# Dots 3-2-3 and sums 2-4-2 of gathered quarters, shorter norms, and a lookup by rank

## The edit

Quarters of the group before are dotted 2, 3, 3 in the dense, first and second gathered step before, and 3, 2, 3 after. They are summed 2, 3, 3 before and 2, 4, 2 after: the sum of the last quarter (n = 7) moves to the next dense step, together with its scaling (`late`), and the sums of n = 1 and 2 move a step later than their dots. The gelu of a step's first quarter goes behind the square of the attention scores. In the norm the half is multiplied in with the epsilon, and the integer shift becomes a multiplication by -0.5, two instructions fewer. In the lookup of the chosen pairs the 64 x 20 comparisons are cut to what each rank can reach: 3 ranks x 14 and 4 ranks x 19 per head, and rank 0 is copied. The closing part works five quarters in place of six.

```diff
-RSQRT_SEED = 1597463007.0
+RANKS = [(k0, k1, 1 + max(n for n, (a, b) in enumerate(PAIRS) if (a + 1) * (b + 1) <= k1)) for k0, k1 in ((1, 4), (4, K))]
+RSQRT_SEED = float(0x5f3759df - (1 << 22) - (1 << 31))
...
-        def quarters(i, j):
-
-            if j == 0:
-                return [(tile(i - 1, 0), 0, 2), (tile(i - 1, 0), 0, 3), (tile(i - 1, 1), 1, 0)]
-            return [(tile(i - 1, 1), 1, q) for q in (1, 2, 3)]
-
-        def quarters_dense(i):
-
-            return [(tile(i - 1, 0), 0, 0), (tile(i - 1, 0), 0, 1), None]
-
-        LAST = [(tile(GROUPS - 2, 0), 0, q) for q in (2, 3)] + [(tile(GROUPS - 2, 1), 1, q) for q in range(QUARTERS)]
+        def quarter(i, n):
+
+            return tile(i - 1, n // QUARTERS), n // QUARTERS, n % QUARTERS
+
+
+        def dotted(i, j):
+            return [quarter(i, 3), quarter(i, 4), None] if j == 0 else [quarter(i, n) for n in (5, 6, 7)]
+
+        def dotted_dense(i):
+            return [quarter(i, n) for n in (0, 1, 2)]
+
+
+        def summed(i, j):
+            return [quarter(i, n) for n in (1, 2, 3, 4)] if j == 0 else [None, quarter(i, 5), quarter(i, 6), None]
+
+        def summed_dense(i):
+            return [None, quarter(i - 1, 7) if i > 0 else None, quarter(i, 0), None]
+
+        LAST = [quarter(GROUPS - 1, n) for n in range(3, 2 * QUARTERS)]
...
-                if three[0]:
-                    gelu(three[0][0], three[0][2])
...
                 ins.then_inc(s_sq, 1)
+                if three[0]:
+                    gelu(three[0][0], three[0][2])
+                if late:
+                    scale_up(late[0], late[2])
                 work(0)
...
-                if dense is None and three[2]:
+                if dense is not None:
                     scale_up(three[2][0], three[2][2])
-                    work(7)
+                work(7)
...
-                link(nc.vector.tensor_scalar(yt[:], mv[:, 1:2], EPS, None, ALU.add))
-                link(nc.vector.tensor_scalar(bits[:], yt[:].bitcast(I32), 1, None, ALU.logical_shift_right))
-                nc.vector.tensor_scalar(y[:].bitcast(I32), bits[:], -1.0, RSQRT_SEED, ALU.mult, ALU.add)
-                link(nc.vector.tensor_scalar(hv[:], yt[:], -0.5, None, ALU.mult))
+
+                link(nc.vector.tensor_scalar(hv[:], mv[:, 1:2], EPS, 0.5, ALU.add, ALU.mult))
+                link(nc.vector.tensor_scalar(y[:].bitcast(I32), hv[:].bitcast(I32), -0.5, RSQRT_SEED, ALU.mult, ALU.add))
...
-                link(nc.vector.tensor_tensor(hit[:], best_f[:].unsqueeze(2).to_broadcast([P, NK, NC]),
-                                             number[:, 0:NC].unsqueeze(1).to_broadcast([P, NK, NC]), ALU.is_equal))
                 hits = hit[:].rearrange("p (h k) n -> p h k n", k=K)
-                link(nc.vector.tensor_tensor(hits, hits, cand[:, 1, :, :].unsqueeze(2).to_broadcast([P, PH, K, NC]),
-                                             ALU.mult))
-                link(nc.vector.tensor_reduce(best_f[:], hit[:], AX_X, ALU.add))
+                places = best_f[:].rearrange("p (h k) -> p h k", k=K)
+                spans = [(hits[:, :, k0:k1, 1:n1], places[:, :, k0:k1], slice(1, n1), [P, PH, k1 - k0, n1 - 1])
+                         for k0, k1, n1 in RANKS]
+                for part, place, n, shape in spans:
+                    last = nc.vector.tensor_tensor(
+                        part, place.unsqueeze(3).to_broadcast(shape),
+                        number[:, n].unsqueeze(1).unsqueeze(1).to_broadcast(shape), ALU.is_equal)
+                link(last)
+                for part, place, n, shape in spans:
+                    last = nc.vector.tensor_tensor(part, part, cand[:, 1, :, n].unsqueeze(2).to_broadcast(shape),
+                                                   ALU.mult)
+                link(last)
+                for part, place, n, shape in spans:
+                    nc.vector.tensor_reduce(place, part, AX_X, ALU.add)
+                link(nc.vector.tensor_copy(places[:, :, 0:1], cand[:, 1, :, 0:1]))
...
                 if patch == 0:
                     fold_bias()
+                if four[0]:
+                    sum_up(*four[0])
                 work(0)
...
-                if three[2]:
-                    sum_up(*three[2])
+                if four[3]:
+                    sum_up(*four[3])
+                if dense == GROUPS - 1:
+                    for n in (1, 2):
+                        sum_up(*quarter(dense, n))
```

More of the change, by code:

```diff
@@ L103, in program @@
         hv = sb("hv", [P, 1])
-        bits = sb("bits", [P, 1], I32)
         y = sb("y", [P, 1])
@@ L413, in program @@
         WEIGHTS = [[2, 2, 2, 2, 0, 1, 2, 1], [2, 2, 0, 0, 0, 0, 0, 0]]
-        HOTS = [[2, 3, 3, 0, 2, 1, 1, 0], [3, 1, 0, 0, 0, 0, 0, 0]]
+        HOTS = [[2, 3, 3, 0, 2, 2, 0, 0], [3, 1, 0, 0, 0, 0, 0, 0]]
         PRODUCTS = [0, 3, 6, 2, 9, 4, 3, 5]
@@ L492, in project, with step @@
                 nc.scalar.copy(va[:, :, 0:DH], B[:, 0:P].rearrange("p (h j) -> p h j", j=DH)).then_inc(s_v, 1)
-            def step(f, three, patch=None, dense=None, work=nothing, ahead=None):
-                if three[0]:
-                    gelu(three[0][0], three[0][2])
+            def step(f, three, patch=None, dense=None, work=nothing, ahead=None, late=None):
                 act.wait_ge(s_s_p, f + 1)
@@ L526, in step @@
                     work(6)
-                if dense is None and three[2]:
+                if dense is not None:
                     scale_up(three[2][0], three[2][2])
-                    work(7)
+                work(7)
                 act.wait_ge(s_dif, f + 1)
                 nc.scalar.activation(ex[:], dif[:], ACT.Exp).then_inc(s_ex, 1)
-                if dense is not None and three[2]:
-                    scale_up(three[2][0], three[2][2])
                 if dense is not None:
@@ L544, in dense_step @@
                 f = i * GROUP + 2
-                step(f, quarters_dense(i), dense=i, ahead=(f + 1, None, f - 1) if gathers(i) else None)
+                step(f, dotted_dense(i), dense=i, ahead=(f + 1, None, f - 1) if gathers(i) else None,
+                     late=quarter(i - 1, 7) if i > 0 else None)
             def gathered_step(i, j):
@@ L554, in work @@
                     back(place)
-                step(f, quarters(i, j), work=work, ahead=(f + 1, None, f - 1))
+                step(f, dotted(i, j), work=work, ahead=(f + 1, None, f - 1))
             act.wait_ge(s_fold, 1)
@@ L591, in layernorm @@
                 link(nc.vector.bn_aggr(mv[:], stats[:]))
-                link(nc.vector.tensor_scalar(yt[:], mv[:, 1:2], EPS, None, ALU.add))
-                link(nc.vector.tensor_scalar(bits[:], yt[:].bitcast(I32), 1, None, ALU.logical_shift_right))
-                nc.vector.tensor_scalar(y[:].bitcast(I32), bits[:], -1.0, RSQRT_SEED, ALU.mult, ALU.add)
-                link(nc.vector.tensor_scalar(hv[:], yt[:], -0.5, None, ALU.mult))
+                link(nc.vector.tensor_scalar(hv[:], mv[:, 1:2], EPS, 0.5, ALU.add, ALU.mult))
+                link(nc.vector.tensor_scalar(y[:].bitcast(I32), hv[:].bitcast(I32), -0.5, RSQRT_SEED, ALU.mult, ALU.add))
                 for _ in range(NEWTON):
                     link(nc.vector.scalar_tensor_tensor(yt[:], y[:], hv[:], y[:], ALU.mult, ALU.mult))
-                    link(nc.vector.scalar_tensor_tensor(y[:], yt[:], 1.5, y[:], ALU.add, ALU.mult))
+                    link(nc.vector.scalar_tensor_tensor(y[:], yt[:], 1.5, y[:], ALU.subtract, ALU.mult))
                 nc.vector.tensor_scalar(dst, src, mv[:, 0:1], y[:], ALU.subtract, ALU.mult).then_inc(done, 1)
@@ L723, in step @@
             def step(f, par, t, three, patch=None, dense=None, hots=nothing, weighs=nothing, ahead=None,
-                     before=None, at_start=None, at_middle=None):
+                     before=None, at_start=None, at_scores=None, at_middle=None):
                 src = h0[:, par, :]
@@ L783, in step @@
                     dots(*three[2])
+                if at_scores:
+                    at_scores()
                 def between():
@@ L830, in dense_step @@
                 f = i * GROUP + 2
-                step(f, f % 2, None, quarters_dense(i), dense=i,
+                step(f, f % 2, None, dotted_dense(i), dense=i,
                      ahead=(f + 1, (f + 1) % 2, None) if gathers(i) else None, before=1,
-                     at_start=(lambda: result(tile(i - 1, 1) - GATHERED)) if i > 0 else None)
+                     at_scores=(lambda: result(tile(i - 1, 1) - GATHERED)) if i > 0 else None)
             def gathered_step(i, j):
                 f = i * GROUP + 3 + j
-                step(f, f % 2, tile(i, j), quarters(i, j),
+                step(f, f % 2, tile(i, j), dotted(i, j),
                      before=j - 1 if j else None,
@@ L874, in _ @@
                     result_dense(i - 1)
-                if n == 2:
-                    result(t - 1)
                 if n < 2:
                     one_hots(i, range(n * CHUNKS // 2, (n + 1) * CHUNKS // 2))
```

(23 more changed lines are left out.)

## The program it belongs to

```python
h = tok(x); h = concatenate([h, txt], axis=1)      # 16 images of 16 patch + 128 text rows, D = 128
h = h + attn(layernorm(h))                          # 8 heads, second order Taylor, causal
h = h + ffn(layernorm(h))
# ffn, for each row: 8 heads, two sub-scores over 128 keys each
s, idx = top_k(sub_scores, 8)
all_scores = s[..., 0, :, None] + s[..., 1, None, :]   # 8 x 8 pairs
best_s, best_pos = top_k(all_scores, 8)                 # 8 heads x 8 = 64 experts of 16384
x = einsum('nd,nhkd->nhk', q_tok, w_down_embed[indices])
vals = gelu(x) * softmax(best_s)
out = einsum('nhk,nhkd->nd', vals, w_up_embed[indices])
```

## Baseline

| | |
|---|---|
| median of 3 runs | 1175.09 us (1174.98 to 1177.57) |
| profiled execution | 1176.53 us, span 1174.8 us |
| TensorE matmul busy | 988.9 us (84%) |
| VectorE busy | 918.4 us (78%) |
| ScalarE busy | 553.9 us (47%) |
| GpSimd busy | 800.4 us (68%), almost all of it issuing gathers |
| chain that ended last | PE 60%, DVE 24%, ACT 7%, issue 6%, POOL 3% |

### Its profile

One profiled execution on the slowest core, in us unless ns is written; L12 is line 12 of the kernel. 1 busy time (PEld: TensorE's weight loads), 2 busy tenths in 40 slices (PEclk: granted clock), 3 DMA queues, 4 the chain that ended last, 5 costly groups with the idle time before them and its releaser, 6 DMA issues.

```text
span 1174.8 us, 21297 instructions
## 1 busy us (share of the span) xinstructions
PE 988.9 (84%) x6557; PEld 737.8 (63%) x6557; DVE 918.4 (78%) x4795; ACT 553.9 (47%) x1427; POOL 800.4 (68%) x789
## 2 busy tenths in 40 slices
PE   8896786899966898987698988698987788987999
PEld 6443454777753677764577674467674567774777
DVE  2876989797789698789889689979688979598550
ACT  2013354564254566244657253656344556427570
POOL 1077777777777777777777775778775777775700
PEclk8798977998988799978899988899998799998999
DMA  2033343687753577744477754377764378773764
GB/s 86 3 97 101 99 152 105 199 270 216 235 152 101 158 254 250 240 140 139 128 241 261 233 155 126 102 239 262 229 193 123 101 228 266 232 239 102 250 201 157
DMA packets 98691, 207.48 MB, mean 177 GB/s; under 512 B 19473, under 2 KB 24338, under 8 KB 98578
## 3 DMA queue, kind: packets, MB, share of 16 engines
q0 software_dynamic: 36864, 100.71, 28.9%
q1 hardware_dynamic: 61138, 105.15, 26.9%
q10 hardware_dynamic: 576, 0.26, 0.1%
HBM read 204.87 MB, written 1.18 MB: 175 GB/s over the span
## 4 chain that ended last, share of the span: by engine, by line
PE 60%; DVE 24%; ACT 7%; issue 6%; POOL 3%; DMA 0%; DVEq 0%
PE X L962 16%; PE X L973 15%; PE ACC L928 10%; DVE stage L692 6%; PE A L949 5%; DVE stage L691 4%; PE A L1061 4%; DVE rows L607 3%; POOL rows L406 3%; DVE top_i L636 3%; ACT rows L446 2%; PE B L1037 2%; DVE top L633 2%; PE A L1062 1%; PE X L892 1%
## 5 line engine op out<-in xcount | busy, mean ns | idle before, releaser
L406 POOL DMA_INDIRECT rows<-in_table,idx x768 | 796.6, 1037 | 311.9 <-issue 232.1
L446 ACT ACTIVATE rows<-rows,vals 128x128 f32<-128x128 f32 x768 | 229.6, 393 | 10.6 <-DVE vals L615 10.6
L949 PE MATMUL A<-stage 64*128 64x128 f32 x1536 | 136.7, 336 | 107.0 <-issue 65.5
L962 PE MATMUL X<-q2Td,stage 128*128 128x128 f32 x1536 | 201.9, 293 | 19.6 <-ACT stage L465 19.3
L962 PEld LDWEIGHTS X<-q2Td,stage 128*128 128x128 f32 x1536 | 195.8, 206 | 30.3 <-issue 28.1
L928 PE MATMUL ACC<-rows,ident 128*128 128x512 f32 x384 | 199.8, 661 | 10.4 <-ACT rows L446 10.4
L949 PEld LDWEIGHTS A<-stage 64*128 64x128 f32 x1536 | 120.4, 236 | 125.1 <-issue 79.4
L973 PEld LDWEIGHTS X<-stage,gd 128*128 128x128 f32 x1536 | 174.8, 192 | 5.3 <-issue 5.3
L973 PE MATMUL X<-stage,gd 128*128 128x128 f32 x1536 | 176.8, 275 | 0.0
L465 ACT ACTIVATE stage<-X 128x512 f32<-128x512 f32 x192 | 114.0, 596 | 123.1 <-PE X L962 117.6
L607 DVE CUSTOM_DVE_ANT_0 rows<-rows,qin 128x128 f32<-128x128 f32 x768 | 166.8, 284 | 4.7 <-DMA rows<-in_table,idx 4.7
(11 more groups left out here) (153 smaller groups left out, 902.6 us busy)
## 6 DMA issues: line engine op xcount, KB each, us to landing
stage<-in_down_t SPq DMA_DIRECT2D x192, 256.0 KB, 4.0
stage<-in_up_t SPq DMA_DIRECT2D x192, 256.0 KB, 3.7
rows<-in_table,idx POOLq DMA_INDIRECT x768
h<-in_txt SPq DMA_DIRECT2D x16, 64.0 KB
gd<-in_patches SPq DMA_DIRECT2D x1, 768.0 KB
out<-res SPq DMA_DIRECT2D x10, 64.0 KB
gd<-in_wq_ffn SPq DMA_DIRECT2D x1, 512.0 KB, 6.1
gd<-in_keys SPq DMA_DIRECT2D x1, 512.0 KB, 6.7
```

Source lines behind the costliest of these rows:

```text
L406: nc.gpsimd.indirect_dma_start(rows[:, k, :], None, table, bass.IndirectOffsetOnAxis(ap=idx[:, j, k:k + 1], axis=0)).then_inc(s_rows[c], 16)
L446: ins = nc.scalar.activation(up, up, ACT.Copy, scale=vals[:, k:k + 1])
L949: last = mm(A[:, 2 * (s % 2) + h, n * P:(n + 1) * P], hot_i[r, buf, n, :], hot_w[r, buf, n, :], start=True, stop=True)
L962: last = mm(X[:, s % 2, n * P:(n + 1) * P], w[:, n, :], q2Td[:], start=True, stop=True)
```

## Timing with the edit

The kernel now needs 1.1% more time.

The changed kernel took 1189.34 us (median of 4 runs, 1188.29 to 1191.35) against 1176.33 us for the kernel before in the same job (4 runs). The ratio is 1.011, with a 95% interval of 1.0093 to 1.0128: slower by 1.1%, 13 us, where 25 us less was forecast. The profiled execution has a span of 1189.6 us against 1174.8 us.

A forecast was written before the change was run, and what follows sets the result against it. Engines alone would allow about 168 us a group, but gathers and waits for rows hold it at 174. Sum: 1175 - 28 (four groups) + 5 (first group) - 2 (close) = 1150 us, range 1128 to 1168.

The forecast's parts named there:

- a middle group would gain 7 us: Each of four groups after the first: 181 us falls to 174 us, a gain of 28 us together.
- The sum and the scaling taken from the second gathered step: Second gathered step: last quarter's sum (3.4 us) and its scaling between two gelus (over 3.4 us) go, about 7 us together.
- A quarter of dots less in the first gathered step: First gathered step, mostly bound by VectorE: one quarter of dots fewer saves 16 x 0.217 = 3.5 us.
- The lookup: First gathered step: cutting the comparisons saves about 1 us of the lookup's 3 x 1.5 us.
- The limit of the gathers: GpSimd in each group: 128 gathers ask for 171.5 us, so a group takes 174 us, not the engines' 168.
- The first group: Start of the kernel: rows of the third and fifth quarters come after their dots' new places, a net loss of 5 us.
- The close: End of the kernel: closing part a sum shorter, last dense step has more, together -2 us.
- The strongest way to the other side: Later buffer frees idle GpSimd some 12 us more per group; with a slow first group, about 1190 us; slower had chance 0.05.

## Looking back

### Why the prediction was wrong

**The main cause of the slowdown is made at the two ends of the kernel, not in its middle.** In the first group no rows lie ready ahead of VectorE: the gathers have just begun, one quarter takes some 20 us, and the change dots the third quarter a step earlier and the fifth ahead of the attention output. VectorE stood 8.3, 3.8 and 8.2 us for rows there. With the fifth quarter's dots alone moved back behind the norms, the first group took 180.5 us in place of 193.3. In the last dense step two sums of 6.9 us in all went ahead of the transposes that open the closing part. With the first group's quarters as before and these two sums behind the transposes, and all else as changed, the kernel took 1169.5 us in place of 1189.3; the marks (the three transposes that end each dense step, one group apart) show 17.1 us of it up to the end of the first group, 7.0 in the last, and 3.6 given back where the two placings meet. The norm and the lookup are innocent: alone they took the kernel from 1177.3 to 1170.1 us. The smaller moves that the change also makes (the gelu behind the square, a piece of the one-hots one place earlier, the order of the closing part) stayed as changed in the run of 1169.5 us, so they are not the main cause; no run takes them one by one.

**The step that failed most: a middle group would gain 7 us, 28 in all.** It gained nothing in the fourth group (180.92 to 180.89 us) and about 1.3 us in the second to fourth together. By the marks of the two traces the forecast was missed by 39.8 us: 19.7 in these three groups, 14.0 in the last group and the close, where this counts the last group as the fourth that was to gain, and 6.1 up to the end of the first. The prediction added up work taken away. In the fourth group six stretches did become shorter, by 4.5 us together, but three became longer, by 2.2, 0.7 and 1.6 us. What each piece was worth at its place came out like this.

- The sum and the scaling taken from the second gathered step were put at 7 us. TensorE does come to the next step's scores 4.4 us sooner after the indices are written (7.94 to 3.55), but the masking of these scores that follows is VectorE's, which still has its weighing, a quarter of dots and a softmax to do: it comes 1.4 us sooner (10.04 to 8.61).
- A quarter of dots less in the first gathered step was put at 3.5 us. It was taken from the place behind the norms, where VectorE otherwise waits for the scores: from the addition of the attention output to the search for the best keys the time fell by 0.5 us, the shorter norms included. With the fifth quarter's dots moved into that free place the stretch grew by 0.2 us and the one ahead of the attention output shrank by 2.2; the kernel took 1168.5 us. The prediction took VectorE for the bound of most of that step; it did not ask which wait the dots hid.
- The lookup gave 0.6 us per search, not 1: its three steps fell from 4.5 to 3.6 us and a copy came on top.
- Costs that were not counted: the third quarter's scaling (4.7 us) now stands on ScalarE ahead of the exponential of the dense step, so the quarter of dots that opens the next step, which used to be done before the transposes, starts only with them, and the next mask comes 2.2 us later. With the exponential ahead of that scaling, and the fifth quarter's dots behind the norms, that mask came back to 5.1 us behind the transposes, and the kernel took 1163.8 us; 1.1 of the 2.1 us went into the stretch behind it, where VectorE waits for TensorE's attention output. ScalarE's load of a table, 1.28 us, stands in that chain too. The Trainium skill ("ScalarE activation tables: per-element evaluation and per-set limits", section "What a function is on this engine") says that two functions of different sets are one load of 1283 ns apart; the trace agrees with its 1.28 us.
- The attention output of the first gathered step is added 0.7 us later behind its mask: VectorE waits 0.9 us for the fifth quarter's rows there, and with every second gather left out that stretch was 1.0 us shorter.
- The opening of the second gathered step, from its mask to the addition of the attention output, grew by 1.6 us (14.27 to 15.89), at a granted clock of 0.60 against 0.88 (0.5 and 1.0 are its two levels, 1.2 and 2.4 GHz, so more of the stretch ran at the lower one), after TensorE had waited 5.6 us for one-hots (the comparisons that VectorE makes for the dense tile's matmuls). The kernel before shows the same within itself: 15.7 us at 0.67 in its second group, 14.3 us at 0.88 in the three that follow. With every second gather left out it was 14.27 us at 0.75, though TensorE still waited 5.5 us at that place. Sixteen filler matmuls in the wait gave 14.28 us at 0.75 in the fourth group, which became 1.3 us shorter; in the second and third the lost time came back behind the attention output, and the whole took 1189.0 us. So the slow opening costs up to 1.6 us of a group, and is no cause of the slowdown as a whole; what makes the clock fall there is not shown.

**The limit of the gathers was wrong by size and place.** The prediction let engines alone take 168 us and the gathers hold the group at 174, with 5 us of waiting. The time that gathers ask for was priced well: in the fourth group the issues took 129.5 us and the gaps behind them some 39, 168 us against the 171.5 of the prediction. But GpSimd had time to wait 11.8 us for a sum there, VectorE's wait for rows was 0.9 us, and with half the gathers left out the group still took 177.6 us. The engines' own order held it, 9.6 us above the 168 that the prediction reached by subtraction.

**The first group was seen but sized too small.** It forecast a net loss of 5 us from late rows. Measured against the kernel before it was 11.1 us up to the end of that group, and 15.9 against the kernel with the norm and the lookup alone. The norm and the lookup alone gave 4.8 us up to there, so the placing by itself cost 15.9. It was right that the third and the fifth quarter would be late; it named no terms for its net of 5 us, and the late rows cost VectorE 20.4 us of waiting.

**The close had the wrong sign.** It forecast -2 us, with "more" sums in the last dense step. It was +6.6 us in the last group, which by the forecast should have gained like the others, and -1.6 in the closing part. The two sums lay bare between the dense sums and the transposes, at their full 6.9 us, while the same 7.0 us behind the transposes were hidden by VectorE's one-hots.

**The strongest way to the other side hit the time (1190 us) for the wrong reason.** It priced 12 us more of GpSimd's idle time in every group. GpSimd did wait 62.5 us for freed places in place of 25.1, some 12 us at a stretch, and the middle groups kept their length all the same; GpSimd's wait was taken out of slack, not out of the group. Its other half, a slow first group, did come.

### What to carry to other kernels

When work is moved between the steps of a pipelined loop, price each piece by what its place hides or delays, not by its length: dots in the shadow of a wait for scores cost 0.2 us, the same dots ahead of the attention output 2.2. A schedule for the steady loop has to be looked at once more at its first and last turn, where buffers are empty and nothing covers the work: here these two turns cost 24 us by the marks, and putting them back alone turned a kernel that took 1.011 times the time before into one that took 0.993 of it. And a scaling that nobody waits for can still hold up an exponential behind it on the same engine.

### What the runs showed that was not expected

The fourth group is 180.9 us long in four different programs: before, with the norm and the lookup alone, changed, and with the two ends put back. In the second of these the searches are 2.0 us shorter and the opening of the second gathered step is longer by 0.9, at a clock of 0.78 against 0.88, as is the way to the dense step's mask by 1.0. Such an exact give-back was not foreseen, and why it comes out even is open.

A gather of 128 rows mostly takes GpSimd 0.95 us and 0.30 us to the next, and 2.8 us pass from the last of a quarter to its landing. Some issues are longer, so the 129 in the fourth group of the changed kernel took 129.5 us and the gaps some 39 us, beside one wait of 11.8 us for a sum to free its place. By these numbers, an estimate, a group would have to fall by some 12 us before that rate alone held it.
